# A decoder layer whose engines take their steps in another sequence, with ten filler turns in place of two

### Which function is being tuned?

```python
x = x + self_attention(layernorm(x))            # q = x @ W_q; lat = layernorm(x @ W_dkv)
                                                # k, v = lat @ W_uk, lat @ W_uv; rotary on q and k
x = x + cross_attention(layernorm(x), ctx_1024) # w1..w4, b1..b4, 16 heads of 16
x = x + ffn(layernorm(x))                       # shared expert + top 2 of 8, silu(gate) * up @ down
```

### Which lines change?

The steps, the waits inside them and the tiles stay as they are. The strings of all five engines are replaced by others. Each string has the same number of each letter as before, but for M: TensorE's string had two of them, and has ten, of which five come first of all, one after the first two steps of the self-attention input, three after three more of them, and one after one more of these steps, the first of the context and the first of the next block. In SyncE's string the second load of x (the first I) comes behind a weight chunk (W) and the first residual load (U), and the unit rows (Z) come much later. The other strings are permuted throughout. The waits that PSUM banks need are worked out from TensorE's new string by the same code. The first and last lines of the strings that matter:

```diff
 ORDER = {
     SYNC: (
-        "IZWUWIWIKWKIIWIWKKIWIUWXWWIKIWISXTFSCDIIKISTXSKKICFDFITXSSIKKCFDIIFSIKTXKDSIFCFKTXISSICFFDSKTXSCDFFK"
+        "WUIWIWIIKKWWIIWIWIWWXIWKUWZIISIKXTKFSDIKCITKXSISCFIDKFITXKSKISICFDFITSXSKKDICFFTSXISCIFKFDKXSTSCDFKF"
         "XCDFFGFG"),
     POOL: (
-        "ZZIZIIZZKIIIIIIIZUVKVUIUIIUVVZIIZIXUVIIIUVVVUXUIIIKIXXIFFITTFTTSSFIISSIFFFIXIIFKFTFFTTTSSSSKIIFXIFIF"
-        "XFFIIFXFFTFTTTFSISIISSFKXIFFIFIFFTFTTXFTFISFISSSIIFXKFFTIFFTFXFTTFFSSFSSKFXFFFFTFXFTFTFTFSSSSXFFXFFF"
-        "FFFFFFGFFGFFFGGGFGFGFGGG"),
+        "ZZIIIIZKZIIIIIZKUIUZIVUIIUVVVIIZIZXUIIIUUVUVVVIIXIIXKXIFIFTTTFTFSSSSIFIIFFXKIFIFIFTTFTTXSSSSIIFIKIFX"
+        "FFTIFIXFTFFFTTFSISSSIIFXKIFFFITITTFTXFFFFIFISSSSIIFXFFXFIFTTFTFKTFFSSFSSFXFFKFXFFFFTFTTTSFSSSXXFFFFF"
...
     VECTOR: (
-        "IWIWIWIIWIIIIWWIIKIUIVIUWIVIVUIUKVWIKIWIUIVUIVKUVIXUVXIVXIVUWIUVIXUWIWIABIUABVUAIBVUAWBVIWXIATXBWATB"
...
-        "DDFKTSFFTSSKXXCXFXCDFDCCCFCDCCDFDDDDFFFFCFCDFDFCDGGGGFGGFGFGFGGFG"),
+        "IIWWIWIIWIIIIWIWIKWIIUVIUVIUKIVUIVIKWIWUIVUIVUUVIVXWVIXKIUXWIUVIXUVIWIABIWUIABUVIABVIUAVBWIXWTABXASB"
...
     TENSOR: (
-        "IIMIIIIKIMIUVIKUUIVUVIVVUUUIVVUKVUIVIUVIUKVUUIVIVUVVXUVVIXVUUVIUVUIUVIBAUAUABIBVAUABBVUAABBIAVABIBAT"
-        "ABTSXBABTSXSFTKFFFFTFDSKFFSFDCFDCDFCFDTCITFCTFSFTSITDSFIDSTFFDFIDTSTTFCFSFCTSIFSTCDCTFFISCFSFDXTSFCF"
...
-        "STFSDTSFFCFDSFSFCTSDKFCDSFCFDCDFCXFDCXFFDFFFDFFFCFCFFCFDCFFCFFDCFFDDFDFCDCFFCDDCDCDFCDFFCFDFFDCDFFFF"
-        "GFFGFGGGGFFFFGGGGGFFFFFFGGFGGFFGFGGFGGGFGGGGGGGGFFFFGGGG"),
+        "MMMMMIIMIIIMMMIKIMIVIUKUUVVIUUIVVUUIKVUVVUIUVIUVIVUUVVIUVVKUIVXVUUXIUUVVIUVIABUIVUBABAUVIAABVBIUBAAV"
+        "BAIBABATBABSTXASBXTSFTKFFFFFTKDSFDFFDSFCFDICFCDTCFTICTFSTFISDFSTSFTDFCDTSDTSFCTSFFCTSIFFTCDIFSCTFSFI"
...
+        "FDCDFFFFFGFFGGGGGFFFFGGGFGFGFFGGFFFGFFGGGFFGGGGFGGGGGGGGFGFFFGGG"),
 }
```

More of the change, by code:

```diff
@@ L244 @@
+        "FFTIFIXFTFFFTTFSISSSIIFXKIFFFITITTFTXFFFFIFISSSSIIFXFFXFIFTTFTFKTFFSSFSSFXFFKFXFFFFTFTTTSFSSSXXFFFFF"
+        "FFFFFFGFFFGFGFGGFGFGFGGG"),
     SCALAR: (
-        "WWIWWKZIWIWIIIKIKUWIVUVUIWVUIVKIWVUUWIVIUKVXWVIIVXUIUVWUIUAVWBUIAVBAWABBAISTBWTIABXTSXSTFKFFSTFFSDTF"
-        "TICTSTSFFTDSSDDITDTISCFTFSCTCTDCSFKSIICSTXFSXDTCFKSTTTIFKCTSSDSSFTFDSCDIFCDFDSTIDCFTCSTSFCITFIXFSTXF"
-        "SCTKDFTFSTFTICTSFSKSIDSIFFCDSDCDFTCSFDFTDTCSTICISXFTDCFSXTFSTFTKSTTFFIFDTCDSDTDSDFSITFFSDISCFCTSCFTF"
@@ L248 @@
-        "KCSTIICXFTSDFXSTSCTFTFSTFFKFTCSSTDSTSKFCTSCFFCSCSFFFTSTCXTSDFDFSXDCFFDTDTFFSDTTFCSTSFSSKTFFDSCCDSCFD"
-        "CDCFDXFDXCFFDFFFFCFCDCCDCDDCDFCDFFDFFGFGGFGFGGFFGFGFGGFGGG"),
-    VECTOR: (
-        "IWIWIWIIWIIIIWWIIKIUIVIUWIVIVUIUKVWIKIWIUIVUIVKUVIXUVXIVXIVUWIUVIXUWIWIABIUABVUAIBVUAWBVIWXIATXBWATB"
-        "SAXBFSTFXSFTFTKFFSSDKDCDCDDCICCFIIITIFTTITSTSFTISTXSTXSISXDCFXSDSCIKCDFFCKCDCFICDFCDIDDTFTFFISTISITF"
-        "ITSSXTDSXFTXTCISXFCSISKCFCDKCCDDCICFFDFIDFIDDIFITFFSISTTSTXFTDXSCTXSTTFDCSIXSCSIKCFDDCDKCDFIDDCCIFTF"
-        "TFTIFIFFFTISISTDSXTFXSTTXCDSXSFCDSSFCCDCDCFDCCDDTKFFTFTFTFSFSFKSTXSXTFTXTSCSFCXCSFSDFCDCDCDCCFFDFDTF"
-        "DDFKTSFFTSSKXXCXFXCDFDCCCFCDCCDFDDDDFFFFCFCDFDFCDGGGGFGGFGFGFGGFG"),
@@ L256 @@
-    TENSOR: (
-        "IIMIIIIKIMIUVIKUUIVUVIVVUUUIVVUKVUIVIUVIUKVUUIVIVUVVXUVVIXVUUVIUVUIUVIBAUAUABIBVAUABBVUAABBIAVABIBAT"
-        "ABTSXBABTSXSFTKFFFFTFDSKFFSFDCFDCDFCFDTCITFCTFSFTSITDSFIDSTFFDFIDTSTTFCFSFCTSIFSTCDCTFFISCFSFDXTSFCF"
[L259 to L262, removed]
-        "STFSDTSFFCFDSFSFCTSDKFCDSFCFDCDFCXFDCXFFDFFFDFFFCFCFFCFDCFFCFFDCFFDDFDFCDCFFCDDCDCDFCDFFCFDFFDCDFFFF"
-        "GFFGFGGGGFFFFGGGGGFFFFFFGGFGGFFGFGGFGGGFGGGGGGGGFFFFGGGG"),
+        "WWIWZWIWIKIIWKIWKUIVIUWVUIVUIWKVUIVUVWIVIWUVXIUXIUWVIUVWUVBAIUIBAVWKBWAABTIASIBATBSXTXSTFSKFFTFSFDIT"
@@ new lines @@
+        "FTKCTSTSFSFTDSDDTSDCTCSTFIFCTICSDTSCIISFXFTXSFDCTKSTTKTFITCSSDSSFFTDDCDCSFDFTCIFSITDCTTSICFSTIFSXTFS"
+        "CTXTFKDSFFTFIKCTSFSSSDIFFSDCTDFCDSCDTIFTCDSTFIICFTSXFTSXTSTCFDTKFTSFFITFDCTDSDSDSDFTSDFFIISCCFFSTFCT"
+        "DCSTICSIXFFTSXSTCFFTSTFKTFFKCSSTSSFTCFSDFTCFCSTFCSTFKTCSXFTFSDDXFSDFDCSFDFTTFDTTCSSSTSFCSDCFTKCFSDCF"
+        "DDCDFXDFXFCDFFFFFCFCDCCDCDDCDFDFFCDFFGGFGFFGGFFGGGFGFGFGGG"),
+    VECTOR: (
+        "IIWWIWIIWIIIIWIWIKWIIUVIUVIUKIVUIVIKWIWUIVUIVUUVIVXWVIXKIUXWIUVIXUVIWIABIWUIABUVIABVIUAVBWIXWTABXASB"
+        "TAXBFSTFXSFTFKTFFDSDSIDKCDCDCICCFITITFSTTSITFISTXSITSXITCXFDSXDCSICSKDFFCKCFCDCFCDIDTDDFITFFIISTTFSI"
+        "TITSXTTSXSFCXSIDSCXSFKIDFDCCKCDCIFFCCFIDFDTDDFFFISTISTSTIXTIFSDXTITTXSCFSXCSDSKDFCCDICDKDFICDDTCCITF"
+        "FTFIFIFFFISTDISTFDTSXSXTTXCSFSXDSCSFCCCFDCCDCKFFDTFDDFTFFFSTTKSTSXFTXSTTXSCFSXFCSSFDCCCDCDCCFDFDDFTD"
+        "FDFTSKFSFTSKXXCXFDXDCFCCCFCDCCDFDDDDFFFFCFDCFDFCDGGGGFGGFGFGFGGFG"),
@@ new lines @@
+    TENSOR: (
+        "MMMMMIIMIIIMMMIKIMIVIUKUUVVIUUIVVUUIKVUVVUIUVIUVIVUUVVIUVVKUIVXVUUXIUUVVIUVIABUIVUBABAUVIAABVBIUBAAV"
+        "BAIBABATBABSTXASBXTSFTKFFFFFTKDSFDFFDSFCFDICFCDTCFTICTFSTFISDFSTSFTDFCDTSDTSFCTSFFCTSIFFTCDIFSCTFSFI"
+        "DCFXSFTFXCFDFTSKCFDFTSCKTCTCIDFCTDFCTSDFSDIDSTFSFFDSDCTDICFFDFCFSFTISCFDTFIFTSFFTCDSITFCSFXFSFTFCXST"
+        "FFTFFTKCFSDFFFDCKFCDFICFFTDCICSFTSDISFDFSFDFFSCDSTDFFCFDSCTDIFSTCFDTIFFDSIFTCFFCTXDFSTFXFSTFFCTSKTCF"
+        "TDFSFCFDKDCFFFDICFTDFTFCDITCFFDSTDSDISDFSDTFFIFFFSCDSFCFSIFCFTFDSCTIFDSCTFCFXFTFSXFSFFFTSCFFTCFSTFCT"
+        "FFCFFFDFCTCDKFCFSFDSKSTSTDFSCFDFFFFCTSCTFFSFCFTSFCSFTFFFTCXFSFTXDFSDFFFDFCFDFSDFSFFFFTDCCTFDCTFCTDCF"
+        "FCDSDSTSDKSTDFCTSFFCDFSCFFTSDKSFCDFFDCDFXCFDXFDFCFFDFFDCFFCFFCFDFCFFCFFFCFDFDDFCDCFFCDCDDCDFCDFFFDCF"
+        "FDCDFFFFFGFFGGGGGFFFFGGGFGFGFFGGFFFGFFGGGFFGGGGFGGGGGGGGFGFFFGGG"),
```

### Where does the old version spend its time?

How to read it: one execution, slowest core, us unless ns; L and a number is a source line. 1 busy time by engine, 2 the same in 40 slices (tenths; PEclk the granted TensorE clock), 3 DMA queues, 4 the chain that set the end, 5 groups by cost and what they waited for, 6 DMA issues and landing times.

```text
span 449.2 us, 12233 instructions; the slowest of 8 cores (446.7 to 449.2 us)
## 1 busy us (share of the span) xinstructions
PE 398.2 (89%) x4826; PEld 338.0 (75%) x4826; DVE 348.1 (77%) x899; ACT 239.9 (53%) x489; POOL 222.6 (50%) x236
## 2 busy tenths in 40 slices
PE   1467888877899999999899999999989999998996
PEld 0246777756688978898689978887878788776885
DVE  4458899999968998899979889877946875777532
ACT  2424665764278737763776368646654563352331
POOL 5637758350285626565445654574137315401674
PEclk9759999979999999999999999999999999999999
DMA  7453655531232130321443122121240024002201
GB/s 207 117 136 97 165 129 136 149 107 36 97 88 69 33 102 27 119 61 39 118 152 87 38 64 92 53 80 55 71 104 20 2 71 120 2 26 96 96 1 47
DMA packets 43845, 37.16 MB, mean 83 GB/s; under 512 B 5644, under 2 KB 40844, under 8 KB 42764
## 3 DMA queue, kind: packets, MB, share of 16 engines
q1 hardware_dynamic: 43788, 36.38, 28.3%
HBM read 21.38 MB, written 2.16 MB: 52 GB/s over the span
## 4 chain that ended last, share of the span: by engine, by line
PE 55%; DVE 17%; POOL 8%; DMA 5%; SPq 4%; issue 4%; ACT 4%; POOLq 0%; DVEq 0%; ACTq 0%
PE gate_up_bank L1278 16%; PE score_bank L1455 8%; PE down_bank L1278 8%; PE setup_bank L1278 7%; PE out_bank L1484 5%; PE out_bank L1278 4%; DMA coef_rows<-coef_scratch_ffn 3%; SPq L674 3%; PE out_bank L1492 2%; PE score_bank L1278 2%; DVE top_score L1181 2%; DVE rotary_parts L1104 1%; PE setup_bank L1287 1%; POOL hidden L830 1%; POOL rotary_parts L814 1%
## 5 line engine op out<-in xcount | busy, mean ns | idle before, releaser
L953 ACT ACTIVATE probs<-score_bank 128x512 f32<-128x512 f32 x102 | 60.0, 598 | 32.8 <-PE score_bank L1455 29.8
L1278 PE MATMUL gate_up_bank<-xT_hi_ffn,wide_hi 128*128 128x256 f16 x280 | 76.4, 273 | 0.1
L1181 DVE TENSOR_REDUCE top_score<-score_bank 128x4 f32<-128x512 f32 x102 | 68.5, 684 | 10.2 <-PE score_bank L1455 9.6
L1278 PE MATMUL gate_up_bank<-xT_hi_ffn,wide_lo 128*128 128x256 f16 x280 | 76.2, 272 | 0.0
L1278 PE MATMUL gate_up_bank<-xT_lo_ffn,wide_hi 128*128 128x256 f16 x280 | 76.2, 272 | 0.0
L836 POOL TENSOR_TENSOR hidden_lo<-hidden,hidden_hi 128x512 f16<-128x512 f32 x35 | 40.5, 1156 | 51.3 <-ACT hidden_hi L989 51.3
L830 POOL TENSOR_TENSOR hidden<-hidden,coef_rows 128x512 f32<-128x512 f32 x28 | 35.5, 1269 | 52.1 <-DVE hidden L1255 33.8
L803 POOL TENSOR_SCALAR_AFFINE_SELECT probs<-probs 128x512 f32<-128x512 f32 x64 | 40.6, 646 | 31.7 <-ACT probs L953 31.3
L814 POOL TENSOR_TENSOR rotary_parts<-rotary_parts 128x512 f32<-128x512 f32 x16 | 22.2, 1386 | 33.4 <-DVE rotary_parts L1104 33.4
L989 ACT CAST hidden_hi<-hidden 128x512 f16<-128x512 f32 x35 | 21.6, 618 | 31.9 <-POOL hidden L830 31.9
L1278 PE MATMUL down_bank<-down_hi,hidden_hi 128*128 128x256 f16 x112 | 30.6, 273 | 0.8 <-POOL hidden_lo L836 0.8
(11 more groups left out here) (288 smaller groups left out, 1204.0 us busy)
## 6 DMA issues: line engine op xcount, KB each, us to landing
coef_rows<-coef_scratch_ffn SPq DMA_DIRECT2D x7, 1024.0 KB, 6.7
x_in<-in_x SPq DMA_DIRECT2D x8, 256.0 KB, 3.2
ctxT_in<-in_ctxT SPq DMA_DIRECT2D x16, 128.0 KB, 2.4
x_again<-in_x SPq DMA_DIRECT2D x8, 256.0 KB, 4.0
q_packed_selfo<-self_qk_hi SPq DMA_DIRECT2D x64, 32.0 KB
k_packed_selfo<-self_qk_hi SPq DMA_DIRECT2D x32, 64.0 KB, 2.4
k_packed_crosso<-cross_qk_hi SPq DMA_DIRECT2D x32, 64.0 KB, 2.8
q_packed_crosso<-cross_qk_hi SPq DMA_DIRECT2D x32, 64.0 KB, 2.4
```

Of the source, the lines that this page charges most:

```text
L953: nc.scalar.activation(probs[s][:, g * HG:(g + 1) * HG, :], bank[:, :].rearrange("p (h q) -> p h q", h=HG), ACT.Exp, scale=SCORE_SCALE).th ...
L1181: nc.vector.reduce_max((top_prompt if b in PROMPT[z] else top_score)[s][:, heads:heads + HG], bank[:, :].rearrange("p (h k) -> p h k", h=H ...
L1278: last = mm(dst, a, b, start=(n == 1 and not opened), stop=(closes and n == 3 * len(pairs)), skip_group_check=True)
```

### How fast was the old version?

| what | before |
|---|---|
| device time, median of 3 runs | 451.28 us (450.25 to 451.38) |
| profiled execution, its own time | 450.93 us |
| its span, slowest core (core 3) | 449.2 us |
| TensorE busy | 398.2 us (89%), 4826 matmuls |
| VectorE busy | 348.1 us (77%) |
| ScalarE busy | 239.9 us (53%) |
| GpSimd busy | 222.6 us (50%) |
| TensorE's share of the chain that ended last | 55% |
| VectorE's share of that chain | 17% |
| GpSimd's share of that chain | 8% |

### Did it help?

New time over old: 0.9844, so faster.

The kernel after takes 443.73 us (median) against 450.69 us before, measured side by side. The ratio is 0.9844, 95% interval 0.9821 to 0.9867: about 7.0 us, or 1.6%, faster. In two of its five runs the cores of one die had a lower clock and the time was longer (467.10 and 486.03 us); the ratio goes by the other three. Its profiled execution took 443.32 us, with a span of 441.6 us on the slowest core (core 5).

A forecast was written before the change was run, and what follows sets the result against it. TensorE was taken to bound the steady state, with the start waiting on a chain over VectorE, GpSimd and TensorE, and cold. 451.3 - 0.5 (steady state) - 1.6 (start) = about 449.2 us, range 444.5 to 453.5.

The forecast's parts named there:

- a small net effect of either sign: Steady state: TensorE bounds, a new sequence can win back only remaining idle time, 1 to 3 us per 50; 0.5 us gain taken.
- The start was sized at 1.6 us: Start: fillers warm cold TensorE, speeding first turns and projections; 1.5 to 2 us counted, 1.6 us in the sum.
- the 8.18 us at which TensorE began: Start: TensorE's first work begins at 8.18 us; the five fillers ahead of it use time TensorE spent waiting.
- the 0.5 + 1.4 us that I counted for the first four turns and the projection: Start: if five fillers warm TensorE, four turns of 1.10 us give back about 0.5 us, the query projection 1.4 us.
- a lead of the start reaches the end only in part: From start to end: only part of the start's gain shortens the time, so 1.5 to 2 us is counted.
- two cores of the kernel before, 10 us of full clock apart: Cores 7 and 3, mean clocks 0.995 and 0.973, yet spans only 2.5 us apart: evidence that leads arrive in part.
- a busy VectorE behind the start: After the start VectorE is the tighter engine, 19.18 of 20 us busy from 80 to 100 us, swallowing part of TensorE's gain.
- The stalls that I named as the way to the other side: Above all in the start: steps placed ahead of late data; a few unabsorbed 1 us stalls would end at about 454 us.

### Why was the prediction wrong?

Forecast were 449.2 us in a range of 444.5 to 453.5 us; measured were 443.73 us. The direction was right, the size was not, and the time lies below the range.

**The main cause.** TensorE waits less, in two parts of which each was run alone. With the old sequence up to 103 us and the new one only after it the kernel takes 446.84 us against 450.79 us (ratio 0.9920, about 3.6 us). TensorE then stands idle 12.6 us between 104 and 440 us, against 16.1 us before. With the new sequence only up to 100 us the kernel takes 448.01 us (ratio 0.9941, about 2.7 us). Together that is 6.3 of the 7.0 us. Which single moved step shortened which wait was not separated.

**The step that failed most: "a small net effect of either sign", sized at 0.5 us, for the steady state.** It measured about 3.6 us. I took the 0.5 us from one stretch, 150 to 200 us, where TensorE was busy 48.83 of 50 us. That stretch did stay as it was (48.74 us after). But the whole steady state held 16.1 us of idle time, in some thirty waits of up to 1.7 us. The new sequence took 3.5 us of them, 3.0 us between 200 and 350 us, where I had not looked: waits for ScalarE's exponentials fell from 2.6 to 1.3 us, for the split maxima from 2.2 to 1.1 us, and those for the packed cross-attention maxima (1.6 us) no longer show. The prediction itself put the idle time that could be won back at 1 to 3 us in each 50 us, and then gave no reason for winning almost none.

**The start was sized at 1.6 us and gave 2.7 us, and for a reason that I had only in part.** I put it down to the fillers. With eight fillers taken out, the new kernel takes 444.92 us, 1.2 us more, with intervals that overlap (0.9821 to 0.9867 with them, 0.9844 to 0.9896 without). With them put in, the old one takes 450.13 us, ratio 0.9989 with an interval up to 1.0005. What I missed is that a GpSimd fill ran beside VectorE's first normalise and stretched it from 0.74 to 2.18 us; the new sequence moved the fill away. Put back alone in the new kernel, it costs 1.8 us (445.49 us). I had read the 8.18 us at which TensorE began as given, though the chain of waits of the kernel before held the 2.19 us of two instructions in front of it, against 0.75 us for the same two later (start us, us, what):

```profile
5.86 2.19 DVE x_in L1034 x2
...
28.36 0.75 DVE x_in L1034 x2
```

The fill and the fillers are not the whole of it. With ten fillers and three later fills in the old sequence the kernel takes 449.15 us, and the median core starts its first feed-forward turn at 103.16 us, against 105.26 us before and 100.18 us after. The other 3.0 us come from steps of the start that were not taken apart.

**The fillers and the fill depend on each other.** That the fillers would warm the query projection was right only where the work follows them closely. With the fill in its old place the first turn starts at about 8 us, and the projection takes 2.5 to 2.7 us on all eight cores even with ten fillers. With the fill moved, it takes 1.5 us on four cores (new sequence) or five (old sequence). So the 0.5 + 1.4 us that I counted for the first four turns and the projection came on some of the cores, at 0.4 and 1.25 us. They do not decide the time by themselves: the slowest core of the new kernel is one of the four with the fast projection. Its granted clock from 80 to 100 us is 0.83, against 0.91 or 1.00 on the seven others. What makes it the last was not tested.

**A step that was right for another reason: that a lead of the start reaches the end only in part.** With the new sequence only up to 100 us the median core starts its first feed-forward turn 4.6 us earlier, and the time is 2.7 us shorter. I had argued with two cores of the kernel before, 10 us of full clock apart and only 2.5 us apart at the end, and with a busy VectorE behind the start. But those two cores start this turn 1.8 us apart (104.55 and 106.36 us), so what was absorbed was absorbed ahead of it. With the ten fillers alone the key projection of the context took 1.5 us in place of 2.7 us on four cores, and the median core reached this turn only 0.1 us earlier. Behind it the lead stays: from this turn to its end a core takes 341.9 to 343.1 us in the kernel before and 340.9 to 343.3 us with only the start new. What shrinks the gain is that the time is that of the slowest core, and the core that comes last to this turn is 2.5 us earlier (104.38 against 106.88 us). With the new sequence behind it the same stretch takes 337.9 to 339.4 us. That is the 4 us of the steady state again, on every core.

**What held.** The fillers do speed up the key projection of the context, which takes 2.7 us on all cores of the new kernel with two fillers and 1.5 us on seven of eight with ten. The stalls that I named as the way to the other side did not come: in the run that changed only the sequence after 103 us, none of TensorE's waits there grew by more than 1 us.

### What carries over to other kernels?

Before sizing a new sequence, add up all idle time of the bounding engine over the whole stretch, not over one good window: here 16.1 us in 336 us, none of it in a wait over 1.7 us, and a fifth of it could be had by order alone. Compare the slowest core with the slowest and the median with the median; a lead of the median core is not yet a shorter time. Compare the duration of each instruction on the starting chain with that of its later repeats; one that was three times longer pointed here at a neighbour engine, and not at a wait, and moving the neighbour's fill was worth 1.8 us. Fillers warmed the work behind them only where it followed closely, and even then on about half of the cores, so look first at what delays that work, and judge by all cores.

### What did the runs show of the hardware?

**A GpSimd instruction can hold up VectorE without any semaphore.** In the four kernels here with a fill of 96x2048 right behind the first rstd step, the two scalings of 128x256 float32 take 2.2 us on nearly all cores (1.7 to 2.2 us); in the four without it, 0.7 us on all. Before, the fill ends at 7.57 us and the first of the two scalings at 7.72 us. On all 32 cores of those four kernels the first scaling ends 0.14 or 0.15 us behind the fill's end, whether it began 0.08 or 0.52 us behind the fill's start. So it waits for the fill's end and does not run at a shared rate. The Trainium skill says in "SBUF — State Buffer", section "SBUF: two separate sides", that VectorE shares its second pair of ports with GpSimd. A GpSimd instruction and a VectorE one that needs this pair exclude each other: the first to start holds it for its whole instruction, and the other is blocked. This case's traces agree.

An instruction with two inputs in SBUF was held up as well, beside a GpSimd instruction that reads SBUF (1.09 us against 0.42 us). VectorE's timeline of the kernel before:

```profile
20.32 1.09 DVE L1135 TENSOR_TENSOR latT_split<-latT,latT_split 64x256 f16<-64x256 f32 x1 [1.81 <-ACT latT_split L877]
```

GpSimd's timeline of the kernel before:

```profile
19.98 1.15 POOL L796 TENSOR_TENSOR ctxT_lo<-ctxT_in,ctxT_hi 128x512 f16<-128x512 f32 x1
```

And VectorE's timeline of the kernel after, where GpSimd does nothing between 17.82 and 18.48 us:

```profile
17.91 0.42 DVE L1135 TENSOR_TENSOR latT_split<-latT,latT_split 64x256 f16<-64x256 f32 x1 [1.81 <-ACT latT_split L877]
```

**The cores of one run differ in when the clock falls.** In the kernel after, the query projection takes 1.5 us on four cores (a matmul every 0.11 us, the 2.4 GHz level). It takes 2.3 to 2.7 us on the four others, which go over to one every 0.21 us (the 1.2 GHz level) within its first five matmuls. The TensorE instructions ahead of it are the same on all. The Trainium skill says in "TensorE: Matmul & The Clock Gate", section "What's actually happening", that the gate's look at TensorE's activity runs freely and does not begin with the kernel, so that the number of slow matmuls varies. The difference between the cores is in line with it; no run here shows when the look begins.
